# Moving weight loads, weight transposes, the last key stores and the rows of ones around the context stage of a perceiver block

**Profiler page.** The page is one execution under the profiler, slowest core; times in us unless marked ns, Lnnn a source line. Parts: engine busy times, 40 slices in busy tenths (PEclk is TensorE's granted clock), DMA queues, the critical chain, the costliest instruction groups (busy, mean ns, idle before and its releaser), DMA issues.

```text
span 710.6 us, 15013 instructions
## 1 busy us (share of the span) xinstructions
PE 651.3 (92%) x5873; PEld 447.2 (63%) x5873; DVE 518.4 (73%) x1036; ACT 413.9 (58%) x784; POOL 56.5 (8%) x99
## 2 busy tenths in 40 slices
PE   4999998999999999985878999999999858599997
PEld 3888886755555555544656555555555434489997
DVE  4565653979999999714548799999998064668784
ACT  3333334168888888851311788888888614346663
POOL 3000000001000100100000000100100330300000
PEclk9999999579999999996977799999999979699999
DMA  6385678513243237491000223323420100205430
GB/s 214 124 290 178 231 220 269 95 45 79 58 91 76 60 90 160 123 238 24 0 1 0 46 54 83 90 48 89 91 46 2 67 23 1 89 0 166 160 118 16
DMA packets 40023, 68.55 MB, mean 96 GB/s; under 512 B 12176, under 2 KB 23064, under 8 KB 36888
## 3 DMA queue, kind: packets, MB, share of 16 engines
q1 hardware_dynamic: 39960, 67.68, 34.4%
HBM read 50.50 MB, written 17.04 MB: 95 GB/s over the span
## 4 chain that ended last, share of the span: by engine, by line
PE 85%; DVE 8%; DMA 3%; ACT 2%; issue 1%; SPq 1%; DVEq 0%
PE psum L1244 83%; DVE mx L956 2%; PE psum L1263 1%; DMA k_parts<-arena 1%; DMA pbuf<-in_ctx 1%; DVE pbuf L1075 1%; PE psum L1295 1%; DMA kst<-k_parts 1%; DVE x L1033 0%; DVE rs L863 0%; DVE stats L845 0%; DVE rs L854 0%; ACT pbuf L664 0%; DVE rs L1130 0%; DVE w_rows L1185 0%
## 5 line engine op out<-in xcount | busy, mean ns | idle before, releaser
L956 DVE TENSOR_REDUCE mx<-psum 128x1 f32<-128x512 f32 x512 | 317.9, 683 | 24.2 <-PE psum L1244 20.7
L664 ACT ACTIVATE pbuf<-psum 128x512 f32<-128x512 f32 x512 | 274.7, 603 | 55.2 <-PE psum L1244 43.6
L1244 PE MATMUL psum<-kst,qst 50*128 50x256 f32 x1024 | 208.5, 326 | 2.7 <-DVE mx L956 1.9
L1244 PEld LDWEIGHTS psum<-qst,kst 50*128 50x128 f32 x1024 | 139.7, 192 | 94.5 <-ACT pbuf L664 80.6
L1244 PE MATMUL psum<-qst,kst 50*128 50x256 f32 x1024 | 197.8, 316 | 0.9 <-ACT pbuf L664 0.5
L1244 PE MATMUL psum<-pbuf,vst 128*17 128x256 f32 x2048 | 163.4, 393 | 0.0
L1244 PEld LDWEIGHTS psum<-kst,qst 50*128 50x128 f32 x1024 | 148.5, 199 | 9.0 <-DVE mx L956 4.3
L1244 PEld LDWEIGHTS psum<-pbuf,vst 128*17 128x17 f32 x2048 | 34.5, 96 | 35.4 <-issue 1.8
L643 ACT ACTIVATE arena<-psum,zero_col 128x512 fp32r<-128x512 f32 x16 | 11.0, 689 | 46.7 <-PE psum L1244 46.7
L557 POOL COPY vst<-values 128x512 f32<-128x512 f32 x32 | 19.6, 613 | 233.5 <-PE psum L1244 127.7
L564 POOL CAST qst<-qst 2x256 fp32r<-2x256 f32 x32 | 12.7, 396 | 279.9 <-ACT qst L673 279.9
(11 more groups left out here) (193 smaller groups left out, 899.0 us busy)
## 6 DMA issues: line engine op xcount, KB each, us to landing
k_parts<-arena SPq DMA_DIRECT2D x16, 1024.0 KB, 4.6
kst<-k_parts SPq DMA_DIRECT2D x64, 256.0 KB, 4.5
kst<-k_parts SPq DMA_DIRECT2D x64, 128.0 KB, 4.5
pbuf<-in_ctx SPq DMA_DIRECT2D x8, 512.0 KB, 4.4
expert_raw<-in_L_ffn_gate_w SPq DMA_DIRECT2D x4, 512.0 KB, 3.9
expert_raw<-in_L_ffn_up_w SPq DMA_DIRECT2D x4, 512.0 KB, 4.8
expert_raw<-in_L_ffn_down_w SPq DMA_DIRECT2D x4, 512.0 KB, 5.7
pbuf<-in_L_ffn_gate_w SPq DMA_DIRECT2D x4, 512.0 KB, 3.7
```

The source lines that it names most:

```text
L664: nc.scalar.activation(pbuf[:, g % NBUF, n % 2 * BANK:(n % 2 + 1) * BANK], score_bank(g0, n), ACT.Exp, scale=SCALE).then_inc(probs, 1)
L956: nc.vector.tensor_reduce(mx[:, u % 2, k:k + 1], max_bank(g0, k), AX.X, ALU.max).then_inc(max_part, 1)
L1244: return nc.tensor.matmul(o, lhsT, rhs, start=start, stop=stop, **k)
```

**Starting point.**

| what | value |
|---|---|
| median of 3 runs | 711.56 us (711.25 to 713.9) |
| the profiled execution | 712.31 us, its span 710.6 us |
| TensorE / VectorE / ScalarE busy | 92% / 73% / 58% of the span |
| mean granted TensorE clock | 0.93 |
| chain that ended last | TensorE 85%, VectorE 8%, DMA 3% |
| last values of the context stage on VectorE | end at 111.97 us |
| weight transposes and their product on TensorE | 112.12 to 116.78 us |
| load of one context chunk, 512 KB | 4.4 us from issue to landing (median) |
| store of one chunk's keys of one layer, 1024 KB | 4.6 us from issue to landing (median) |

**Reference program.**

```python
def _L0_xattn_ref(query, key, value, Wq, Wk, Wv, Wo, bo):   # 256 queries, 4096 keys, 16 heads of 16
    q, k, v = heads(query @ Wq), heads(key @ Wk), heads(value @ Wv)
    attn = softmax(einsum('bhqd,bhkd->bhqk', q, k) * SCALE)
    return merge(einsum('bhqk,bhkd->bhqd', attn, v)) @ Wo + bo
...
    x = x + L0_xattn(layernorm(x), ctx, ctx, ...)   # ctx_1024 is 4096 x 256, x is 256 x 256, float32
    x = x + L0_attn(...)    # a batch of one key: value projection times output weight
    x = x + L0_ffn(...)     # adapters
    x = x + L1_xattn(layernorm(x), ctx, ctx, ...)
    x = x + L1_attn(...)    # causal linear attention, weights Wq, Wk, Wv, Wp used transposed
    x = x + L1_ffn(...)     # routed experts
```

**Modification.** SyncE issues the weights for later stages after the second round of context loads and ahead of the third (before: after the last), so the last keys' stores follow their loop directly. GpSimd sets the rows of ones by memset, where two DMAs each did. The five weight transposes and the value product go between the first head's maxima, in other banks; four of the eight query stacks are done before the maxima and four between them.

```diff
             fetch_and_send(1)
-            with sp.Fori(2, CHUNKS // 2) as it:
-                fetch_and_send(it)
-
             for layer in range(LAYERS):
 ...
                              (ln_b[:], column(a["L1_ffn_ln_b"])), (w_r[:], rows(a["L1_ffn_router_w"]))):
                 sp.dma_start(dst, src).then_inc(in_l1, 16)
+            with sp.Fori(2, CHUNKS // 2) as it:
+                fetch_and_send(it)
+
             for u in range(2):
                 send_k(CHUNKS // 2 - 1, u)
 ...
-            def set_ones(b):
-                for side in range(2):
-                    r = SIDE * side + SHIFT
-                    sp.dma_start(kst[r:r + 2, b:b + 2, :]...,
-                                 ones[0:2, :]...).then_inc(ones_sent[b // 2], 16)
 ...
+            def set_ones(b):
+                for layer in range(LAYERS):
+                    pool.wait_ge(k_sent[layer][b], 16 * (CHUNKS // 2))
+                for side in range(2):
+                    r = SIDE * side + SHIFT
 ...
+                    nc.gpsimd.memset(kst[r:r + 2, 2 * b:2 * b + 2, :].bitcast(F32), 1.0).then_inc(ones_set[b], 1)
 ...
+                first = 2 if layer else 4
+                pe.wait_ge(to_stack_set, 1 + 6)
+                for p in range(first):
+                    stack_queries(layer, p)
                 if layer == 0:
-                    pe.wait_ge(to_stack_set, 1 + 6)
-                    pe.wait_ge(raw_sb, 5)
-                    for p in range(PAIRS):
-                        stack_queries(layer, p)
-                    pe.wait_ge(vo_sb, 1)
-                    pe.wait_ge(ones_sent[0], 32)
 ...
+                    pe.wait_ge(k_rest, 4 * CHUNKS)
+                    pe.wait_ge(v_sb, CT * CHUNKS)
+                    pe.wait_ge(ones_set[0], 2)
                 pe.wait_ge(q_stacked, PAIRS * layer + 1)
                 for k in range(NMAX):
 ...
                     maxima(layer, 0, k)
-                    if layer and 2 + k < PAIRS:
-                        stack_queries(layer, 2 + k)
-                pe.wait_ge(q_stacked, PAIRS * (layer + 1))
+                    if first + k < PAIRS:
+                        stack_queries(layer, first + k)
+                    if k == PAIRS:
+                        pe.wait_ge(q_stacked, PAIRS * (layer + 1))
+                    if layer == 0 and PAIRS <= k < PAIRS + 5:
+                        turn_weight(k - PAIRS)
+                    if layer == 0 and k == PAIRS + 6:
+                        value_out()
 ...
-            turn_weights()
             pe.wait_ge(in_q, 16 * Q_LOADS)
             attention(0)
```

More of the change, by code:

```diff
@@ L294, in perceiver @@
         sent = sem("sent")
-        ones_sent = [sem(f"ones_sent{b}") for b in range(2)]
+        ones_set = [sem(f"ones_set{b}") for b in range(2)]
         in_raw = sem("in_raw")
@@ L366, in wide @@
             return b.partition_broadcast(P)
-        RAW_BANK = (2, 3, 0, 1, 0)
+        RAW_BANK, VO_BANK = (2, 0, 1, 2, 0), 1
         LAYER = ("L0_xattn", "L1_xattn")
@@ L454, in attention @@
                         load_keys(layer, it, u)
-            def set_ones(b):
-                for side in range(2):
-                    r = SIDE * side + SHIFT
-                    sp.dma_start(kst[r:r + 2, b:b + 2, :].rearrange("p b (r n) -> p (b r) n", n=P).bitcast(F32),
-                                 ones[0:2, :].unsqueeze(1).to_broadcast([2, 2 * TILES, P])).then_inc(ones_sent[b // 2], 16)
             def first_keys(u):
@@ L467, in first_keys @@
                     sp.wait_ge(k_sent[1][0], 16 * (CHUNKS // 2))
-                    sp.wait_ge(const_set, 1)
-                    set_ones(0)
                 elif u == 2:
                     sp.wait_ge(k_sent[1][1], 16 * (CHUNKS // 2))
-                    set_ones(2)
             def load_adapters():
@@ L564, in copy_shift @@
                 nc.gpsimd.tensor_copy(qst[r:r + 2, head, :], qst[SHIFT:LOW, head, :]).then_inc(shift_sb[1], 1)
-            def attention(layer):
+            def set_ones(b):
[3 more added lines that the diff above has]
+                    r = SIDE * side + SHIFT
+                    if b or side:
+                        pool.wait_ge(ones_set[0], 1 + b)
+                    if b and side:
+                        pool.wait_ge(ones_set[1], 1)
+                    nc.gpsimd.memset(kst[r:r + 2, 2 * b:2 * b + 2, :].bitcast(F32), 1.0).then_inc(ones_set[b], 1)
+            def attention(layer):
+                if layer == 0:
+                    pool.wait_ge(index_set, 1)
+                    set_ones(0)
+                    set_ones(1)
+                    pool.wait_ge(ones_set[1], 2)
                 pool.wait_ge(v_sb, CT * CHUNKS)
@@ L687, in attention @@
                                    psum[:, p % 2, :].rearrange("p (h n) -> p h n", h=2)).then_inc(q_stacked, 1)
+                if layer == 0:
+                    turn_weights()
                 stack_shift(H * layer, 0)
@@ L700, in turn_weights @@
                 act.wait_ge(vo_ps, 1)
-                nc.scalar.copy(w_vo[:].rearrange("p c n -> p (c n)"), bank(7)).then_inc(vo_sb, 1)
+                nc.scalar.copy(w_vo[:].rearrange("p c n -> p (c n)"), bank(VO_BANK)).then_inc(vo_sb, 1)
             def one_key():
@@ L949, in _ @@
             dve.wait_ge(v_sb, CT * CHUNKS)
-            dve.wait_ge(vo_sb, 1)
             nc.vector.memset(psum[:, 6:8, :], 0.0).then_inc(quads_zeroed, 1)
@@ L1327, in _, with turn_weight, value_out @@
                         queries(0)
[L1329 to L1344, removed]
+            def turn_weight(n):
+                if n == 0:
+                    pe.wait_ge(in_raw, 16 * RAW_LOADS)
+                if n >= 3:
+                    pe.wait_ge(raw_sb, n - 2)
                 for c in range(DC):
                     for t in range(DC):
-                        last = mm(pair(7)[:, c, :], w_raw[0][:, t, c * P:(c + 1) * P], w_o2[:, t, :], t == 0, t == DC - 1)
+                        last = nc.tensor.transpose(pair(RAW_BANK[n])[:, c, t * P:(t + 1) * P],
+                                                   w_raw[n + 1][:, t, c * P:(c + 1) * P], ident[:])
+                last.then_inc(raw_ps, 1)
+            def value_out():
+                pe.wait_ge(raw_sb, 3)
+                for c in range(DC):
+                    for t in range(DC):
+                        last = mm(pair(VO_BANK)[:, c, :], w_raw[0][:, t, c * P:(c + 1) * P], w_o2[:, t, :], t == 0, t == DC - 1)
                 last.then_inc(vo_ps, 1)
@@ L1453, in attention @@
             def attention(layer):
+                first = 2 if layer else 4
+                pe.wait_ge(to_stack_set, 1 + 6)
+                for p in range(first):
+                    stack_queries(layer, p)
                 if layer == 0:
-                    pe.wait_ge(to_stack_set, 1 + 6)
-                    pe.wait_ge(raw_sb, 5)
-                    for p in range(PAIRS):
-                        stack_queries(layer, p)
-                    pe.wait_ge(vo_sb, 1)
-                    pe.wait_ge(ones_sent[0], 32)
-                else:
-                    stack_queries(layer, 0)
-                    stack_queries(layer, 1)
+                    pe.wait_ge(k_rest, 4 * CHUNKS)
+                    pe.wait_ge(v_sb, CT * CHUNKS)
+                    pe.wait_ge(ones_set[0], 2)
                 pe.wait_ge(q_stacked, PAIRS * layer + 1)
@@ L1479, in attention @@
                     maxima(layer, 1, k)
-                pe.wait_ge(ones_sent[1], 32)
+                if layer == 0:
+                    pe.wait_ge(ones_set[1], 2)
+                    pe.wait_ge(raw_sb, 5)
+                    pe.wait_ge(vo_sb, 1)
                 for n in range(RING):
```

**Predicted.** TensorE's projections were taken to bound the kernel up to 112 us, then the last keys' way to the first maxima. Terms of 0.2 + 1.5 + 1.5, about 3 us slower, gave 714.6 us, range 706.5 to 721.

**After the run.** Change in run time: +2.2%.

The changed kernel takes 726.53 us (median of 5 runs, 722.36 to 727.66) against 711.25 us (median of 5 runs, 708.76 to 713.9): ratio 1.022, 95% interval 1.0193 to 1.0246. The forecast had been 714.6 us, range 706.5 to 721.

The account below looks back on a forecast made before the run.

Parts of the forecast that it names:

- the term for this work, 1.5 us: First head's maxima, a stretch VectorE paces: most of the 4.7 us of moved transposes and product fits, 1.5 us lost.
- That the weight transposes run beside the wait for the keys and do not end it: Before the first maxima: the transposes, 112.12 to 116.78 us, run while the first head's keys load, landing at 122.2 us.
- The keys' path, 5.7 us won: Last keys to first maxima: their store takes 4.1 us less, two ones DMAs leaving SyncE save 1.6 us; together 5.7 us.
- The stall of the third round, 5.9 us: Context stage: weights delay chunk 4's load to about 54.5 us, so TensorE stands about 5.9 us and later chunks slip equally.
- 1.5 us for a clock drop behind it: Context stage: TensorE's wait for chunk 4 may bring the granted clock down to 0.50, costing another 1.5 us.
- the 0.2 + 1.5 of the forecast: Up to the first maxima: 0.2 us left as late loads and earlier keys nearly cancel, plus 1.5 us for the clock drop.

**Why the prediction was wrong.**

**The main cause.** Slower was forecast, by 3 us; it was 15.3 us. The main cause is the TensorE work that the change puts between the first head's row maxima, five weight transposes, their product and four query stacks: it lengthens the stretch from the first reduction to the row maxima from 9.69 to 23.46 us. With that interleaving alone, all transfers as before, the kernel took 722.76 us against 710.28; with the interleaving undone and all the rest of the change kept, the stretch was 9.69 us again. The second cause is that the third round of context loads is issued late: 8.7 us, against 5.6 us that the earlier keys gave back. By the two traces that makes 13.8 + 8.7 - 5.6 = 16.9 us, by the medians 15.3.

**The step that failed** was the term for this work, 1.5 us: "with three banks of lead most of the 4.7 us of transposes and product fits". It took a stretch that VectorE paces, 0.60 us for a reduction, for one with room on TensorE, priced the work at the full clock, and left out the four query stacks, which had no term at all. The clock was granted at 0.50 from 120.9 to 144.8 us, after TensorE had idled 2.98 us for the first keys. A step of maxima and a stack then took 1.87 us and one of maxima and a transpose 1.76 us, of which the maxima took 0.72; at the product VectorE waited 3.0 us. What is over 0.60 us a reduction makes 5.1 us for the four stacks, 5.8 for the five transposes and 3.0 for the product, together 13.9, where the stretch grew by 13.8. Nor was the half clock new: the kernel before fell to 0.50 at 124.4 us, inside the same maxima, which kept VectorE's pace there because TensorE had nothing else to do. The prediction had read this 0.50, though only from 130 us on, and had used it for a stall elsewhere. The Trainium skill, page "TensorE: Matmul & The Clock Gate", section "What's actually happening", says that the throttled clock is the default and activity releases it. The trace agrees in that 0.50 was granted after the idle time and 1.00 again behind the 3.8 us of the product; the interleaved work ahead of the product, in which the records show TensorE busy nearly all the time, ran at 0.50 throughout.

**How much of it is the clock.** With 20 spare transposes in the wait and the moved work in another order the clock stayed at 1.00 and the stretch took 14.62 us: about 8.8 of the 13.8 us are the clock's. The steps bear this out: 0.78 us less for each of four stacks, 0.74 for each of five transposes, and VectorE's wait at the product 1.07 us instead of 3.02, together 8.8; a stack step fell from 1.87 to 1.09 us also where the order had been left alone. The other 4.9 us are TensorE's work itself: at the full clock too a step of maxima and a transpose takes 1.02 us, over the 0.60 of a reduction, and the product 2.0 us.

**That the weight transposes run beside the wait for the keys and do not end it** was true by a hair only: in the trace of before the query stacks behind them ended at 122.02 us and the first maxima followed the keys at 122.31. That is the same as saying that this work was free where it stood, and that keys which come sooner would find it in their way. With it put back there and the rest of the change kept, the earlier keys gained nothing: the kernel took 720.19 us, and the first reduction came 91.70 us after the transpose of the context's chunk 3 (ahead of the stall) instead of 82.05.

**The keys' path, 5.7 us won** because the last keys' store no longer queues behind weights and two DMAs are not issued, was right in the sum, and in part by luck: the store took 4.21 us instead of 8.70, 4.5 us less (forecast 4.1), and the issues ahead of the last key load 2.4 us less (forecast 1.6), but that load took 5.32 us instead of 4.19. With the interleaving kept and the stall taken out the first reduction came 5.6 us sooner than before.

**The stall of the third round, 5.9 us** of TensorE waiting for chunk 4, whose load now follows the weights, **and 1.5 us for a clock drop behind it**, was right in kind and a little small, 7.4 us against 8.7: TensorE stood 6.84 us for chunk 4, the clock went to 0.50 during the wait and was back at 1.00 by 60 us. With the two loads issued ahead of the weights, and the rest as in the changed kernel, the first reduction came 8.7 us sooner, and the kernel took 716.04 us. So the late loads and the earlier keys did not nearly cancel: 3.1 us were lost between them, against the 0.2 + 1.5 of the forecast.

**What stays open.** The start and the late part of the changed kernel's profiled execution are 3.6 and 3.3 us shorter than before's, with the same instructions. The traces show TensorE's pace in both. At the start the eight transposes of one chunk take 1.07 us after and 1.94 us before; in the other five traces the start is 37.65 and 37.72 us long where they take 1.07, and 39.05 to 40.07 where they take 1.94. Behind the row maxima the clock is at 0.50 for 14 us after and 19 us before, and between 300 and 345 us of the trace of before its mean is 0.81, where the same instructions after have 0.89. Why the pace differed there, and which of this would come again in other executions, was not tried.

**What to carry to other kernels.**

Before work is moved off a wait, see whether it was free there, and price the place where it goes by the engine's own step at the clock that this place shows, not by the pace of the engine that it feeds. A stretch that another engine paces need not have room for it: here VectorE took 0.60 us a step, and TensorE at half clock 0.72 us for the maxima between other work and 1.04 to 1.15 us for a moved piece. And what is issued early on an in-order engine pushes back everything behind it: 31 small DMAs held SyncE for 16.6 us, while a 0.5 MB load with a date to meet stood behind them.

**What the runs showed of the hardware.**

The same work ran at either clock. In the changed kernel the clock was at 0.50 for 24 us, from 120.9 to 144.8 us, although TensorE's records show it busy without a gap for most of that time. Where 2.35 us of spare transposes went ahead of the first maxima, the stretch began at 1.00, and what followed differed with the order of the moved work, in one trace of each: with transposes and product first the clock stayed at 1.00 for some 15 us and fell at 140.0 us, when TensorE had ended its last maxima; with the stacks first it fell at 131.6 us, 7 us behind the first reduction, behind steps that hold maxima alone. In the kernel before it fell at 124.4 us, 2 us into maxima that VectorE paces, with no idle time of TensorE over 0.62 us in the 10 us ahead. GpSimd's memset of two rows of 4096 elements takes 3.5 us for each of the four; it ran beside other work and ended no wait.
